# Seven attentions of a four-layer decoder: who writes the normalised rows, and when a residual and a context load are issued

## The chip, the cores and the metric

One core of one Trainium2 chip runs the whole program. The metric is the device time of one execution in microseconds (us). Five engines work side by side, each through its own instructions in their written order: TensorE (PE, with its weight loads shown as PEld), VectorE (DVE), ScalarE (ACT), GpSimd (POOL) and SyncE (SP, which issues DMA transfers). They meet only at semaphores: an instruction may wait until a count is reached, and everything written behind it on its engine waits too.

## The reference

A stack of four layers on 128 sequences of 64 tokens with 128 features; each layer has an attention, a cross-attention (keys and values from a context of the same size) and a feed-forward part, and after each of the twelve the sum with the input is normalised:

```
x = _layernorm(x + _L0_attn_ref(x, ...), axis=-1)
x = _layernorm(x + _L0_xattn_ref(x, ctx_1024, ctx_1024, ...), axis=-1)
...
def _layernorm(x, axis=-1, eps=1e-05):
    m = jnp.mean(x, axis=axis, keepdims=True)
    v = jnp.var(x, axis=axis, keepdims=True)
    return (x - m) / jnp.sqrt(v + eps)
```

Attention has 16 heads of 8 features in the stages that matter here: softmax(q k / sqrt(8) + mask) v, a projection, the residual sum, the layer norm above.

## The kernel before, in words

The 8192 tokens are 64 tiles of 128 rows (two sequences each), kept in `X` on the chip from start to end. Seven stages are built by one function, `attention`: `L0a`, `L0x`, `L1x`, `L1f`, `L2a`, `L2x`, `L3x` (the names are prefixes of the buffers in the profile). `grouped_attention`, the expert stages, the recurrent stage and the last stage are other functions.

`attention` is a software pipeline written by hand. For each engine it has a function `slot(T)`, and `long_pipeline` calls it for T = -6, -5, ... 64 and some more; the middle turns stand in a loop of four slots. In slot T each engine does its piece of several tiles: ScalarE, in this order, copies the turned output of tile T-4 (`OT`, L624; T-5 in `L3x`), copies projections (L634, L639), copies the turned probabilities of tile T-1 (`PT`, L645, twice), in even slots copies values (`VB`, L658, twice), in odd slots copies turned rows (`XT`, L617), then takes the exponential of tile T (`PR`, L670). TensorE makes the scores of T (L532) and projections (L495, L497), turns the probabilities of T-1 (L575) and multiplies them with the values (L588). L575 of slot T waits for the exponential of T-1 and for `OT` of slot T. VectorE takes the row maximum (L693), subtracts it (L712), and for older tiles divides (L719, L727), adds the residual (`RB`, L737), gathers mean and variance (L744, L723) and writes the finished rows of a pair of tiles into `X` (L775), once in two slots. GpSimd takes the variance to the power -1/2 (L417, L419), adds the bias to the residual rows (`XR`, L457) and copies rows.

Four things set the order around the change. `late` is 1 in `L0x`, `L1f`, `L2x`, and 0 elsewhere; where it is 1, VectorE begins a slot with the older tiles (`small`) and ends it with L775, so L737 of the next slot follows directly. Finished rows are written in odd slots in `L0a`, `L1x` and `L2a`, in even slots in the other four. `RB` has two buffers of a pair each, so L737 of a pair waits on the semaphore `out_rows` until the rows of the pair two before are written. And in `L0x` alone (`by_rows`) GpSimd turns rows and context rows by position (L364 to L376) before its residual piece, with the context loaded by SyncE (L321) behind four key transfers (L313) and ahead of two value loads (L331).

Of the kernel before, what the change touches and what calls it, by code (L numbers as in the profile page):

```python
# [10 lines left out]
P = 128  # L11
# [63 lines left out]
def pace(eng, S):  # L75


    eng.sem_inc(S["paced"].sem, 1)
# [61 lines left out]
def build(nc, io, out):  # L140
    ctx = ExitStack()
    with ctx:
# [74 lines left out]
        def attention(L, q, k, v, o, qs=None, ks=None, gq=None, gqs=None, gk=None, gks=None, bq=None, bqs=None, bk=None, bks=None, bo=None,  # L217
# [25 lines left out]
            rs = mem.sb("rs", [P, 2, 2, 2])  # L243
            st6o = mem.sb("st6o", [P, 2, 6])
# [52 lines left out]
            with nc.Block() as block:  # L297
                @block.sync
                def _(sp):
                    def slot(T):  # L300
# [6 lines left out]
                        K, N, R_ = T + 2, T + 4, T + 6  # L307
                        if K.ok:
# [5 lines left out]
                        if (turn_c or tally or by_rows) and R_.ok:  # L314

                            if by_rows:
                                made(sp, "rope_parts", 4 * R_.p - 6)
                            else:
                                made(sp, "means" if tally else "ctx_normed", R_.p - 1)
                            pace(sp, S)  # L320
                            sp.dma_start(CS[:, R_.u, :, :], io["ctx"][bass.ds(R_.p * 256, 256), :].rearrange("(t p) d -> p t d", p=P)).then_inc(parity_sem("rows_in", R_), 16)  # L321
# [23 lines left out]
                def _(g):  # L345
# [32 lines left out]

                    def mean_squares(p, src_, n, dst, read, done):
# [13 lines left out]
                    def slot(T):  # L393
# [33 lines left out]
                        if T.par == 1 and K.ok and qs is not None:  # L427

                            made(g, "o_q", K.p + 1)
                            made(g, "scores", 2 * K.p - 2)  # L430
                            nc.gpsimd.tensor_tensor(QT[:, K.u], RA[:, 1, 0], RA[:, 1, 1], ALU.add).then_inc(S["q_roped"].sem, 1)
                        N = T + 4
# [20 lines left out]
                        A = T - 3 - late  # L453
                        if A.par == 0 and A.ok and bias_row is not None:

                            made(g, "res", 2 * (A.p - 1))
                            nc.gpsimd.tensor_tensor(XR[:, A.u], X[:, bass.ds(A.t, 2), :], bias_row.unsqueeze(1).to_broadcast([P, 2, D]), ALU.add).then_inc(S["xres"].sem, 1)  # L457
# [155 lines left out]
                def _(act):  # L613
# [5 lines left out]
                    def slot(T):  # L619
# [51 lines left out]
                        if T.par == 1 and M.ok and turn_c:  # L671
                            rows_of_x(M)
                    long_pipeline(act, slot, drain, 12 if tally else 8)

                @block.vector
                def _(dv):
# [82 lines left out]
                    def slot(T):  # L759
# [1943 lines left out]
```

## Time and profile before

| what | value |
|---|---|
| median of 3 runs | 4216.63 us (4202.7 to 4217.4) |
| the profiled execution, its span | 4211.48 us, 4209.7 us |
| PE, PEld busy | 3651.9 us (87%), 2696.4 us (64%) |
| DVE busy | 3220.5 us (77%) |
| ACT busy | 2222.7 us (53%) |
| POOL busy | 1732.6 us (41%) |
| mean granted TensorE clock | 0.919 of 2.4 GHz |

The shares are averages over stages with different limits, so each stage has to be read by itself. Matmul ends are modelled, so a TensorE shown as always busy need not be at its peak; whether it is, the starts of its groups tell. A row of the timeline merges neighbours of one line: its first number is the start, its second the time from the first start to the last end, and in brackets stands how long the engine had been idle and what ended that.

### The profile page before, as it was taken

The numbers are of one execution on the slowest core, as the hardware profiler recorded it, in microseconds if no ns is written. First come the engines' busy times: TensorE is split into PE (matmuls) and PEld (weight loads), VectorE is DVE, ScalarE is ACT, GpSimd is POOL, SyncE is SP. The second block draws the span as 40 slices with busy tenths as digits, with TensorE's granted clock in tenths as the row PEclk, the third lists the DMA queues.
The fourth block names the chain that finished last, engine by engine and source line by source line (L and its number), as shares of the span: only waits on it lengthen the run. The fifth ranks groups of instructions, "written<-read, shape, count | busy, mean of one in ns | idle before, by whom it ended". The sixth has DMA issues, their size and how long they took to land. (4 is left out here: it accounts for less than half of the span.)

```text
span 4209.7 us, 136015 instructions
## 1 busy us (share of the span) xinstructions
PE 3651.9 (87%) x47928; PEld 2696.4 (64%) x47928; DVE 3220.5 (77%) x7754; ACT 2222.7 (53%) x4048; POOL 1732.6 (41%) x2905
## 2 busy tenths in 40 slices
PE   8996886797999998998987939989989688779986
PEld 6774666465777775776766627767754344457764
DVE  7996886255898886887973479988977577769975
ACT  4665662344444444666862436658854455535553
POOL 4667874655431111223544423332223344435544
PEclk9998885899999999999996969999999788889998
DMA  2002112697000001110004820001112000000001
GB/s 77 28 27 78 56 58 70 179 264 195 18 15 2 0 0 35 44 42 16 16 21 142 244 59 15 14 15 35 33 43 64 13 0 0 1 21 24 24 14 40
DMA packets 306784, 214.71 MB, mean 51 GB/s; under 512 B 51664, under 2 KB 285136, under 8 KB 306384
## 3 DMA queue, kind: packets, MB, share of 16 engines
q1 hardware_dynamic: 246704, 162.31, 13.3%
q0 software_dynamic: 12288, 25.19, 2.0%
q10 hardware_dynamic: 47520, 23.60, 1.9%
q8 instruction: 169, 2.77, 0.3%
q14 instruction: 103, 0.84, 0.1%
HBM read 127.08 MB, written 54.53 MB: 43 GB/s over the span
## 5 line engine op out<-in xcount | busy, mean ns | idle before, releaser
L2375 POOL TENSOR_TENSOR L1a_rs<-L1a_ag,eps 128x1 f32<-128x1 f32 x64 | 13.0, 203 | 396.0 <-DVE L1a_ag L2540 396.0
L1016 POOL DMA_INDIRECT L0f_sorted_x<-X,L0f_IDX x128 | 122.9, 960 | 94.3 <-issue 34.1
L1435 DVE TENSOR_TENSOR L0f_G<-L0f_SG,L0f_psH 128x512 f32<-128x512 f32 x106 | 73.0, 689 | 115.4 <-ACT L0f_SG L1179 73.4
L2464 PE MATMUL L1a_psO<-rest_WO,L1a_OT 128*64 128x128 f32 x2048 | 126.0, 276 | 10.4 <-ACT L1a_OT L2489 8.0
L2398 PE MATMUL L1a_psF<-L1a_XT,rest_WQ 128*128 128x256 f32 x512 | 129.5, 386 | 0.7 <-DVE L1a_KT L2350 0.7
L2464 PEld LDWEIGHTS L1a_psO<-rest_WO,L1a_OT 128*64 128x64 f32 x2048 | 110.7, 137 | 29.7 <-ACT L1a_OT L2489 29.0
L2074 PE MATMUL L3a_psH<-L3a_UT,L3a_WG 128*128 128x512 f32 x128 | 80.9, 718 | 50.2 <-DVE L3a_G L2187 48.7
L1113 PEld LDWEIGHTS L0f_psO<-L0f_WB,L0f_G 128*128 128x128 f32 x848 | 103.6, 193 | 26.1 <-issue 26.1
L645 ACT ACTIVATE L3x_PT<-L3x_psP 128x512 f32<-128x512 f32 x128 | 69.5, 595 | 85.0 <-PE L3x_psP L575 85.0
L575 PE MATMUL L0x_psP<-W,L0x_PR 128*128 128x128 f32 x512 | 80.0, 301 | 31.6 <-ACT L0x_OT L624 21.5
L2398 PEld LDWEIGHTS L1a_psF<-L1a_XT,rest_WQ 128*128 128x128 f32 x512 | 92.6, 191 | 23.2 <-issue 10.0
L1441 DVE TENSOR_TENSOR L1m_YB<-L1m_psO,L1m_WB 128x512 f32<-128x512 f32 x37 | 25.3, 687 | 106.3 <-PE L1m_psO L1113 106.3
L2483 ACT ACTIVATE L1a_PR<-L1a_PR 128x1024 f32<-128x1024 f32 x64 | 67.6, 1057 | 73.9 <-DVE L1a_PR L2506 73.9
L645 ACT ACTIVATE L0a_PT<-L0a_psP 128x512 f32<-128x512 f32 x128 | 69.5, 595 | 65.8 <-PE L0a_psP L575 65.8
L1113 PE MATMUL L0f_psO<-L0f_WB,L0f_G 128*128 128x128 f32 x848 | 103.7, 276 | 0.0
L645 ACT ACTIVATE L2a_PT<-L2a_psP 128x512 f32<-128x512 f32 x128 | 69.5, 595 | 63.0 <-PE L2a_psP L575 63.0
L1039 POOL DMA_INDIRECT L0f_YG<-L0f_sorted_y,rest_IDY x80 | 77.2, 965 | 54.9 <-DMA L0f_sorted_y<-L0f_YB 28.2
L417 POOL TENSOR_TENSOR L1x_rs<-L1x_mv,eps 128x2 f32<-128x2 f32 x32 | 6.2, 195 | 226.6 <-DVE L1x_mv L723 226.6
L693 DVE TENSOR_REDUCE L0x_mx<-L0x_psS 128x16 f32<-128x1024 f32 x64 | 77.8, 1216 | 26.5 <-PE L0x_psS L532 26.0
L575 PEld LDWEIGHTS L0x_psP<-W,L0x_PR 128*128 128x128 f32 x512 | 64.6, 157 | 51.9 <-ACT L0x_PR L670 36.4
L2141 ACT ACTIVATE L3a_GG<-L3a_psH 128x512 f32<-128x512 f32 x64 | 36.6, 596 | 114.4 <-PE L3a_psH L2075 114.2
L2478 ACT ACTIVATE L1a_PT<-L1a_psP 128x512 f32<-128x512 f32 x64 | 38.2, 597 | 109.5 <-PE L1a_psP L2441 107.3
(685 smaller groups left out, 12964.9 us busy)
## 6 DMA issues: line engine op xcount, KB each, us to landing
L0f_WB<-in_w12a SPq DMA_DIRECT2D x53, 312.0 KB, 3.9
L0f_XB<-L0f_sorted_x SPq DMA_DIRECT2D x53, 256.0 KB, 4.0
L0f_sorted_y<-L0f_YB ACTq DMA_DIRECT2D x53, 256.0 KB, 4.2
L1m_WB<-in_w12b SPq DMA_DIRECT2D x37, 321.0 KB, 3.6
L1m_XB<-L1m_sorted_x SPq DMA_DIRECT2D x37, 256.0 KB, 4.0
L1m_sorted_y<-L1m_YB ACTq DMA_DIRECT2D x37, 256.0 KB, 4.1
L0x_VS<-in_ctx SPq DMA_DIRECT2D x64, 128.0 KB, 2.8
L0f_sorted_x<-L0f_AC SPq DMA_DIRECT2D x27, 256.0 KB, 3.8
```

The lines of the kernel that those rows point to most:

```text
L575: m = nc.tensor.transpose(psP[:, hb, j, :], PR[:, A.par, 2 * b:2 * b + 2, :].rearrange("p h k -> p (h k)"), ident)
L645: nc.scalar.activation(PT[:, A.par, 4 * hb:4 * hb + 4, :], psP[:, hb], ACT.Copy).then_inc(S[done].sem, 1)
L693: nc.vector.tensor_reduce(heads4(mx[:, T.par, :].unsqueeze(2))[:, :, :, 0], psSH, AX, ALU.max).then_inc(S["maxed"].sem, 1)
L1016: nc.gpsimd.indirect_dma_start(out=sorted_x[p][:, :], out_offset=bass.IndirectOffsetOnAxis(ap=IDX[:, k, t:t + 1], axis=0), in_=X[:, t, :], ...
L1039: nc.gpsimd.indirect_dma_start(out=YG[:, b % 4, k, t % TB, :], out_offset=None, in_=sorted_y[p][:, :], in_offset=bass.IndirectOffsetOnAxis ...
L1113: m = nc.tensor.matmul(psO[:, J % 2, t, :], G[0:f, J % 2, c, t * P:(t + 1) * P], WB[0:f, J % 4, at:at + D], start=c == 0, stop=c == 1)
L1435: nc.vector.tensor_tensor(G[0:f, J % 2, c, :], SG[0:f, c, :], up, ALU.mult).then_inc(S["g_ready"].sem, 1)
L2074: nc.tensor.matmul(psH[:, c % 2, 0, :], WG[:, c * D:(c + 1) * D], UT[:, A.u, :], start=True, stop=True)
L2398: m = nc.tensor.matmul(bank[:, 256 * j:256 * j + 256], WQ[:, 2 * k + j, :], XT[:, N.u, :], start=True, stop=True)
L2464: m = nc.tensor.matmul(psJ[64 * s:64 * s + 64, :], OT[:, s, c, :], WO[:, s, c, :], start=c == 0, stop=c == QC - 1, skip_group_check=True)
L2478: nc.scalar.activation(PT[:, 0:4, :], psP[:, 0], ACT.Copy).then_inc(S["pt_a"].sem, 1)
L2483: nc.scalar.activation(PR[:, T.par], PR[:, T.par], ACT.Exp, scale=scale).then_inc(S["probs"].sem, 1)
```

## The change

In all seven stages VectorE no longer writes the finished rows. Before, it did (row - mean) * rstd in two instructions per pair of tiles. Now it makes one small factor, `nb` = -mean * rstd, and ScalarE writes the rows as rstd * row + nb, in two instructions after the exponential of the same slot. `out_rows` is counted by ScalarE. In `L0x`, the residual piece of GpSimd moves ahead of the row turning, and the context load moves ahead of the key transfers, with a wait for two more parts of the turning.

```diff
@@ attention, SyncE
+                        if (turn_c or tally or by_rows) and R_.ok:
+                            if by_rows:
+                                made(sp, "rope_parts", 4 * R_.p - 4)
...
+                            sp.dma_start(CS[:, R_.u, :, :], io["ctx"][bass.ds(R_.p * 256, 256), :]...)
                         if K.ok:
                             made(sp, "k_roped" if ks is not None else "o_k", K.p + 1)
...
-                        if (turn_c or tally or by_rows) and R_.ok:
-                            if by_rows:
-                                made(sp, "rope_parts", 4 * R_.p - 6)
...
-                            sp.dma_start(CS[:, R_.u, :, :], io["ctx"][bass.ds(R_.p * 256, 256), :]...)
@@ GpSimd: the residual piece becomes a function, called before rope_rows in L0x, where it stood elsewhere
+                        if by_rows:
+                            residual(T)
                         N = T + 4
...
+                        if not by_rows:
+                            residual(T)
@@ ScalarE, at the end of slot(T)
+                        A = T - 6 - e - late
+                        if A.par == 1 and A.ok:
+                            made(act, "mean_out", A.p + 1)
+                            for a in range(2):
+                                m = nc.scalar.activation(xrow((A - 1 + a).t), RB[:, A.u, a, :], ACT.Identity, scale=rs[:, A.u, 1, a:a + 1], bias=nb[:, A.u, a:a + 1])
+                            m.then_inc(S["out_rows"].sem, 1)
@@ VectorE
                             made(dv, "rstd", A.p + 1)
-                            for a in range(2):
-                                xo = xrow((A - 1 + a).t)
-                                m = nc.vector.tensor_scalar(xo, RB[:, A.u, a, :], mv[:, A.u, a, 0:1], rs[:, A.u, 1, a:a + 1], ALU.subtract, ALU.mult)
-                            m.then_inc(S["out_rows"].sem, 1)
+                            made(dv, "out_rows", A.p - 1)
+                            nc.vector.scalar_tensor_tensor(nb[:, A.u, :], mv[:, A.u, :, 0], -1.0, rs[:, A.u, 1, :], ALU.mult, ALU.mult).then_inc(S["mean_out"].sem, 1)
```

ScalarE in `L2x`, before, around the exponential of an even slot (`VB` the values, `PR` the probabilities, `OT` the turned output, `QK` the queries):

```order
L658 ACTIVATE VB<-L2x_psF 64x32x8
L271 REGISTER_ALU
L670 ACTIVATE L2x_PR<-L2x_PR 128x1024 [waits shifted]
L271 REGISTER_ALU
L271 REGISTER_ALU [waits o_turned]
L624 ACTIVATE L2x_OT<-L2x_psP 128x128 [waits proj]
```

and now:

```order
L665 ACTIVATE VB<-L2x_psF 64x32x8
L272 REGISTER_ALU
L677 ACTIVATE L2x_PR<-L2x_PR 128x1024 [waits shifted]
L272 REGISTER_ALU
L685 ISA [waits mean_out]
L685 ACTIVATE X<-L2x_RB,L2x_nb,L2x_rs 128x128
L685 ISA
L685 ACTIVATE X<-L2x_RB,L2x_nb,L2x_rs 128x128
L272 REGISTER_ALU
L272 REGISTER_ALU [waits o_turned]
L631 ACTIVATE L2x_OT<-L2x_psP 128x128 [waits proj]
```

The two row instructions stand between the exponential and `OT` of the next slot.

VectorE in `L2x`, before, from the end of an even slot into the odd slot behind it (`mx` the maximum, `mv` mean and variance, `rs` rstd):

```order
L712 TENSOR_TENSOR L2x_PR<-L2x_psS,L2x_mx 128x1024 [waits turned_b,maxed]
L271 REGISTER_ALU
L775 ISA [waits rstd]
L775 TENSOR_SCALAR X<-L2x_RB,L2x_mv,L2x_rs 128x128
L775 ISA
L775 TENSOR_SCALAR X<-L2x_RB,L2x_mv,L2x_rs 128x128
L719 RECIPROCAL L2x_rden<-L2x_psB 128x16 [waits pv]
```

and now, as far as the next residual sum (`ON` the divided output, `RB` the sum with the residual rows `XR`):

```order
L726 TENSOR_TENSOR L2x_PR<-L2x_psS,L2x_mx 128x1024 [waits turned_b,maxed]
L272 REGISTER_ALU
L788 SCALAR_TENSOR_TENSOR L2x_nb<-L2x_mv,L2x_rs 128x2 [waits out_rows,rstd]
L733 RECIPROCAL L2x_rden<-L2x_psB 128x16 [waits pv]
L272 REGISTER_ALU
L737 BN_AGGR L2x_mv<-L2x_st 128x2 [waits bn]
L272 REGISTER_ALU
L272 REGISTER_ALU [waits recip]
L741 TENSOR_TENSOR L2x_ON<-L2x_psB,L2x_rden 128x128 [waits o_turned]
L272 REGISTER_ALU [waits proj]
L751 TENSOR_TENSOR L2x_RB<-L2x_psP,L2x_XR 128x128 [waits out_rows,xres]
```

Where L788 stands, two instructions of L775 stood; the sum `RB` waited for `out_rows` before too, but then VectorE counted it itself, a few instructions earlier in its own queue.

SyncE in `L0x`, before (`KB` the keys, `CS` the context rows that GpSimd turns, `VS` the context rows for the values):

```order
L313 DMA KB<-L0x_QK 32x256 [waits scores]
L313 DMA KB<-L0x_QK 32x256 x3
L271 ISA
L321 ISA [waits rope_parts]
L321 DMA L0x_CS<-in_ctx 128x2x128
L331 DMA L0x_VS<-in_ctx 64x4x128 [waits o_v]
L331 DMA L0x_VS<-in_ctx 64x4x128
```

and now:

```order
L316 ISA [waits rope_parts]
L316 DMA L0x_CS<-in_ctx 128x2x128
L272 REGISTER_ALU
L272 ISA [waits o_k]
L322 DMA KB<-L0x_QK 32x256 [waits scores]
L322 DMA KB<-L0x_QK 32x256 x3
L332 DMA L0x_VS<-in_ctx 64x4x128 [waits o_v]
L332 DMA L0x_VS<-in_ctx 64x4x128
```

The context load no longer stands behind the wait for `o_k` and four key transfers.

## Rows read from the trace of the kernel before

**Rows 1.** Busy time in L0x, L2x, L3x: stretch, us, PE PEld DVE ACT POOL, clock, DMA
```profile
400.00:620.00 220.00, 188.08 (x2916) 143.38 (x2921) 189.41 (x381) 141.29 (x263) 177.28 (x311) 0.89 0.19 57
...
2870.00:3070.00 200.00, 200.00 (x3491) 157.24 (x3475) 187.95 (x398) 163.14 (x325) 48.86 (x100) 1.00 0.11 33
3790.00:4030.00 240.00, 226.52 (x3384) 173.48 (x3383) 225.55 (x616) 135.23 (x264) 137.75 (x263) 1.00 0.08 24
```

**Rows 2.** Line L775: ns min/median/max, first and last start
```profile
L775 DVE TENSOR_SCALAR X<-L0x_RB,L0x_mv,L0x_rs x64: 329/576/982, 397.1 to 660.5; 128x128 f32 x48, 128x128 f32<-128x128 f32 x16
...
L775 DVE TENSOR_SCALAR X<-L2x_RB,L2x_mv,L2x_rs x64: 329/340/347, 2873.1 to 3104.5; 128x128 f32 x48, 128x128 f32<-128x128 f32 x16
```

**Rows 3.** Lines L1162, L1406 of the second expert stage; ns as above
```profile
L1162 ACT ACTIVATE X<-L1m_AC,L1m_nb,L1m_rt x64: 477/478/495, 2391.9 to 2506.2; 128x128 f32<-128x128 f32 x64
...
L1406 DVE SCALAR_TENSOR_TENSOR L1m_nb<-L1m_ag,L1m_rt x16: 148/152/162, 2385.2 to 2504.8; 128x4 f32<-128x4 f32 x16
```

**Rows 4.** Timeline of ACT in the second expert stage
```profile
2412.07 1.65 ACT L1162 ACTIVATE X<-L1m_AC,L1m_nb,L1m_rt 128x128 f32<-128x128 f32 x4 [2.67 <-DVE L1m_YB L1441]
```

**Rows 5.** Timeline of ACT and PE, one place each in L1x, L2a, L3x
```profile
1753.60 0.27 ACT L624 ACTIVATE L1x_OT<-L1x_psP 128x128 f32<-128x128 f32 x1
...
1754.19 1.04 PE L575 MATMUL L1x_psP<-W,L1x_PR 128*128 128x128 f32 x8
...
2660.47 0.27 ACT L624 ACTIVATE L2a_OT<-L2a_psP 128x128 f32<-128x128 f32 x1
...
2661.22 1.04 PE L575 MATMUL L2a_psP<-W,L2a_PR 128*128 128x128 f32 x8
...
3903.45 0.28 ACT L624 ACTIVATE L3x_OT<-L3x_psP 128x128 f32<-128x128 f32 x1
...
3903.86 1.04 PE L575 MATMUL L3x_psP<-W,L3x_PR 128*128 128x128 f32 x8
```

**Rows 6.** Timeline of PE, ACT, DVE in L2x, 2886 to 2895
```profile
2886.93 1.04 PE L575 MATMUL L2x_psP<-W,L2x_PR 128*128 128x128 f32 x8
...
2887.60 1.07 ACT L645 ACTIVATE L2x_PT<-L2x_psP 128x512 f32<-128x512 f32 x2
...
2889.53 1.06 ACT L670 ACTIVATE L2x_PR<-L2x_PR 128x1024 f32<-128x1024 f32 x1
...
2890.38 0.29 DVE L737 TENSOR_TENSOR L2x_RB<-L2x_psP,L2x_XR 128x128 f32<-128x128 f32 x1
...
2890.61 0.28 ACT L624 ACTIVATE L2x_OT<-L2x_psP 128x128 f32<-128x128 f32 x1
...
2891.05 1.04 PE L575 MATMUL L2x_psP<-W,L2x_PR 128*128 128x128 f32 x8
...
2893.50 1.06 ACT L670 ACTIVATE L2x_PR<-L2x_PR 128x1024 f32<-128x1024 f32 x1 [0.40 <-DVE L2x_PR L712]
...
2894.47 0.26 ACT L624 ACTIVATE L2x_OT<-L2x_psP 128x128 f32<-128x128 f32 x1
```

**Rows 7.** Line L670: ns, first and last start, in L0x and L2x
```profile
L670 ACT ACTIVATE L0x_PR<-L0x_PR x64: 1049/1057/1060, 363.4 to 649.6; 128x1024 f32<-128x1024 f32 x64
...
L670 ACT ACTIVATE L2x_PR<-L2x_PR x64: 1056/1057/1060, 2842.4 to 3093.9; 128x1024 f32<-128x1024 f32 x64
```

**Rows 8.** One wait in L0x, 400 to 620: us in total, times, longest
```profile
POOL L0x_RA L364 <- DMA L0x_CS<-in_ctx: 31.9, 24, 2.4
```

**Rows 9.** Timeline of ACT and DVE in L0x, 506 to 515
```profile
506.65 1.06 ACT L670 ACTIVATE L0x_PR<-L0x_PR 128x1024 f32<-128x1024 f32 x1
...
507.15 0.28 DVE L737 TENSOR_TENSOR L0x_RB<-L0x_psP,L0x_XR 128x128 f32<-128x128 f32 x1
...
507.61 0.26 ACT L624 ACTIVATE L0x_OT<-L0x_psP 128x128 f32<-128x128 f32 x1
...
510.26 1.06 ACT L670 ACTIVATE L0x_PR<-L0x_PR 128x1024 f32<-128x1024 f32 x1 [0.43 <-DVE L0x_PR L712]
...
514.34 1.06 ACT L670 ACTIVATE L0x_PR<-L0x_PR 128x1024 f32<-128x1024 f32 x1
```

More of the change, by code:

```diff
@@ L243, in attention @@
             rs = mem.sb("rs", [P, 2, 2, 2])
+            nb = mem.sb("nb", [P, 2, 2])
             st6o = mem.sb("st6o", [P, 2, 6])
@@ L307, in slot @@
                         K, N, R_ = T + 2, T + 4, T + 6
+                        if (turn_c or tally or by_rows) and R_.ok:
+                            if by_rows:
+                                made(sp, "rope_parts", 4 * R_.p - 4)
+                            else:
+                                made(sp, "means" if tally else "ctx_normed", R_.p - 1)
+                            pace(sp, S)
+                            sp.dma_start(CS[:, R_.u, :, :], io["ctx"][bass.ds(R_.p * 256, 256), :].rearrange("(t p) d -> p t d", p=P)).then_inc(parity_sem("rows_in", R_), 16)
                         if K.ok:
@@ L313, in slot @@
                                 sp.dma_start(KB[b:P:HQ, K.u, b, :, :].rearrange("p s k -> p (s k)"), KT[b:P:HQ, K.u, :]).then_inc(parity_sem("keys_in", K), 16)
-                        if (turn_c or tally or by_rows) and R_.ok:
-                            if by_rows:
-                                made(sp, "rope_parts", 4 * R_.p - 6)
[L318 to L321, printed above, removed]
                         if keymask and N.ok:
@@ L377, in rope_rows, with residual @@
                                                     RA[:, n, 0].rearrange("p (g b d) -> p g b d", g=8, d=HD), r, ALU.mult).then_inc(S[done].sem, 1)
+                    def residual(T):
+                        A = T - 3 - late
+                        if A.par == 0 and A.ok and bias_row is not None:
+                            made(g, "res", 2 * (A.p - 1))
+                            nc.gpsimd.tensor_tensor(XR[:, A.u], X[:, bass.ds(A.t, 2), :], bias_row.unsqueeze(1).to_broadcast([P, 2, D]), ALU.add).then_inc(S["xres"].sem, 1)
                     def mean_squares(p, src_, n, dst, read, done):
@@ L452, in slot @@
                                 nc.gpsimd.tensor_tensor(keep[0][:, bass.ds(N.t, 2), :], xin, keep[1].unsqueeze(1).to_broadcast([P, 2, D]), ALU.add)
[L453 to L457, printed above, removed]
+                        if not by_rows:
+                            residual(T)
                         Z, Y = T + 4, T - 9
@@ L787, in _ @@
                     long_pipeline(dv, slot, drain, 12 if tally else 8)
-            S.advance(dict.fromkeys(("xs", "rstd", "var_eps", "out_rows", "f_k", "o_k", "o_v"), PAIRS))
+            S.advance(dict.fromkeys(("mean_out", "xs", "rstd", "var_eps", "out_rows", "f_k", "o_k", "o_v"), PAIRS))
             S.advance(dict.fromkeys(("f_tx", "f_q", "f_v", "o_tx", "o_q"), PAIRS), not by_rows)
```

## The prediction, made before the changed kernel ran

> **What bounds the kernel now.** I read the busy time of the attention stages by window first, then the timeline of single slots, then the lines that the change touches. In the steady part of the fifth cross stage L2x, TensorE is busy 200.0 of 200 us at full clock; in L3x 226.5 of 240; only in L0x it is idle for a seventh of the time (188.1 of 220) and its granted clock falls to 0.89 of 2.4 GHz on average [rows 1]. VectorE is busy 94% in L2x and L3x, ScalarE 82% and 56% there [rows 1]. A share does not say who waits, so the timeline has to. The reader is to see in it a ring that TensorE and ScalarE run: the exponential (L670), the copy of the turned output (L624), TensorE's turning of the probabilities (L575), its copy (L645), the next exponential. In L2x, L575 starts 0.16 us after the end of L624 (2890.61 + 0.28 to 2891.05), in L3x 0.13 us after it; in L1x 0.32 and in L2a 0.48 us [rows 5, 6]. So ScalarE's end of slot is on the path nearly everywhere. The places of L1x and L2a are the odd slots, that of L3x and L2x the even one: those where the change puts its two instructions.
>
> **What ScalarE gains, and its price.** The same operation (Identity with scale and bias per row, 128x128, from SBUF into X) is in the kernel already, in the expert stage: 478 ns [rows 3]. Four in a row take 1.65 us [rows 4], so one starts (1.65 - 0.478)/3 = 0.39 us after the other: a pair keeps ScalarE for 0.78 us and its rows are there 0.87 us after it starts. There are 32 pairs in a stage; the first are written in slot 7 or 8, and what is written after slot 63 is followed by no L575, which leaves about 28 pairs per stage whose price can fall on the ring.
>
> **L0a, L1x, L2a, L3x.** Here VectorE does the residual sum late in its slot, long after the rows that it waits for, so only ScalarE's own queue counts: L624, and L575 behind it, come 0.78 us later, less the rest between the two that is no handover. How long a handover is I bound by the shortest rest that rows 5 and 6 show, 0.13 us, and by nothing; I take the middle, 0.065. L2a: 0.78 - (0.48 - 0.065) = 0.36 us per pair, over 28 pairs 10 us. L1x: 0.78 - (0.32 - 0.065) = 0.52, 15 us. L0a runs the same order on both engines and I give it the mean of the two, 12 us. L3x: 0.78 - 0.065 = 0.71, 20 us. Together 57; with a handover of 0.13 or of nothing it is 65 or 50. TensorE does not make it up: behind L575 its work is back to back up to the next one. What VectorE saves is no help, since the exponentials behind it are not late for its sake there.
>
> **L1f, L2x.** Here a second wait comes in. VectorE begins the odd slot with the residual sum L737, which needs the buffer whose rows ScalarE now writes at the end of the even slot just before. Before, VectorE had written them itself. Queued behind L737 are the statistics, the maximum and the subtraction of that slot, and so the next exponential. The ring becomes: even exponential to the place of L624, 1.08 us (2889.53 to 2890.61); both row instructions, 0.87; L737 to the odd exponential, 3.12 (2890.38 to 2893.50); exponential to L624, 0.97; L624 to L575, 0.44 (2890.61 to 2891.05); L575 to L645, 0.67 (2886.93 to 2887.60); L645 over the value copies to the even exponential, 1.93 (to 2889.53) [rows 6]. The sum is 9.08 us. A pair takes (3093.9 - 2842.4)/31.5 = 7.98 us now [rows 7]. If the row instruction can follow the exponential after 0.97 us, as in the odd slot, it is 8.97. I take 9.02: 1.04 more, 29 us per stage, 58 for both (L1f runs the same code on these engines). If the wait of L737 hid, only 0.78 - 0.065 would be left, 20 per stage; that is the low end, and 31 the high one.
>
> **L0x.** The same ring, by its own rows: 0.96 (506.65 to 507.61), 0.87, L737 to the odd exponential 3.11 (507.15 to 510.26), odd to even exponential 4.08 (to 514.34) [rows 9]: 9.02 us. But a pair takes (649.6 - 363.4)/31.5 = 9.09 us there already [rows 7], since GpSimd waits for the context rows, 31.9 us in 24 waits [rows 8], and others behind it; where that does not disturb, two even exponentials are 7.69 us apart (506.65 to 514.34) [rows 9]. The two moves of the change are made for that wait: the load no longer stands behind the key transfers and their wait for L630, though it now waits for all four parts of the turning two pairs before, which are long done by then. The moved residual piece (one instruction of GpSimd) stands ahead of the row turning instead of behind it; what is queued behind it is the turning, which had been waiting for the load. So the moves are worth up to 9.09 - 7.69 = 1.40 us per pair, 39 us, and the ring of ScalarE and VectorE takes it all back: 9.02 against 9.09, which I set to nothing. Below it could be -39 (rows hidden, load in time), above +39 (the load still late by as much, on top of the ring). VectorE's own instruction is dearer there, 576 ns against 340 [rows 2], but it leaves a queue that then waits for ScalarE.
>
> **The rest.** VectorE loses two instructions of 340 ns and gains one like L1406, 152 ns [rows 2, 3], all beside other work. At the end of a stage the last rows come by one engine more, 0.15 + 0.87 us instead of two times 0.34, some 0.4 us with a handover, 3 us for seven stages.
>
> **A rule of the skill.** Row 3 has 478 ns for one such instruction on ScalarE, row 2 has 340 on VectorE. The Trainium skill, ScalarE: Activation LUTs, Rules for kernel authors, says that plain multiplications and additions belong on VectorE, and budgets about 0.3 us plus 0.83 ns per element for an ACTIVATE. For 128 elements that is an estimate of 0.41 us, 0.07 below the measured one; by it some 190 pairs would each lose up to 0.14 us less, and the sum would be about 27 us smaller. The measured duration decides.
>
> **Sum.** 57 + 58 + 0 + 3 = 118 us. On the profiled execution's 4211.5 us that is 4329.5; the median of the runs is 5 us above the profiled one, so I predict 4335.
>
> **Rivals.** *VectorE is the bound.* For it: its 94% in L2x and L3x [rows 1]. Then each pair would gain 2 x 0.34 - 0.15 = 0.53 us, in L0x 2 x 0.576 - 0.15 = 1.0, over 28 pairs 89 + 28 = 117 us: 4100. Against it: TensorE is never idle in L2x [rows 1], and the even exponential there starts only when the copies before it on ScalarE are through. *ScalarE hides its rows.* It has 18 to 44% idle time [rows 1]; if its rows fell into that, six stages would stay and L0x would gain its 39 us: 4178. Against it: engines run in order, and the idle time lies before L645, not behind the exponential. *TensorE's clock falls too.* In the new gaps TensorE would be idle for 1.0 of 9.0 us in L1f and L2x, and 0.7 us more per pair in L3x. It kept full clock in L3x at 94% busy and not in L0x at 85% [rows 1]. If these three stages ran at 0.89 as L0x did, TensorE's 8 us per pair would take 12% more, 1 us; with between half and all of that on the path, 42 to 84 us more: about 4395. This rival ends on the same side. The one that turns the sign is the second or first; the point from which it decides is whether L624 is late behind the rows by more than the rest shown in rows 5 and 6.
>
> **How the numbers follow.** The forecast has 0.78, the lower clock 0.13, hidden rows 0.05, VectorE as the bound 0.04. The forecast's own range, with 50 to 65, 40 to 62 and -15 to +20 for L0x, is 4293 to 4365; to hold 8 in 10 with the lower clock I take 4285 to 4400. About 0.5%, 21 us, is what a measurement of this kernel can tell from no change. Faster: the two cases, 0.08, of which a little stays within; within 0.5%: 0.02, with a rest of the low end; slower: 0.90.
>
> **What would show it.** In the changed profile: two row instructions of about 0.48 us in ScalarE between exponential and output copy; idle time of TensorE before the turning of the probabilities, ended by ScalarE's output copy, in all seven stages; in L1f, L2x and L0x idle time of VectorE before the residual sum, ended by ScalarE's row instruction, of about 1 us in each pair; a pair in L2x of about 9.0 us, in L2a about 0.4 longer than now; GpSimd's wait for context rows in L0x gone, and the stage no shorter. It is wrong if the output copy follows the exponential as early as now, if a pair in L2x stays near 8.0 us, or if L0x becomes clearly shorter.

## The result

The changed kernel takes 4370.95 us (median of 8 runs, 4362.56 to 4379.92) against 4212.01 before (median of 8, 4195.59 to 4217.4): 1.0381 times as long, 95% interval 1.0362 to 1.0400. The forecast was 4335 with a range from 4285 to 4400, and 118 us more in the sum; it came to 157 us in the span (4366.9 against 4209.7). So the sign and the kind of the price were there, and a quarter of its size was not. The sections below are about that quarter too.

The page of the changed kernel, busy time by engine (us, share of the span, instructions):

```profile
PE 3707.5 (85%) x47928; PEld 2708.1 (62%) x47928; DVE 3135.3 (72%) x7530; ACT 2398.9 (55%) x4496; POOL 1735.3 (40%) x2905
```

VectorE lost 85 us of work, ScalarE gained 176, and the span grew by 157: engines that are both idle for a quarter or more of the time, so the shares say nothing of the cause. The stretches answer to [rows 1] (start and end, length, busy time of PE, PEld, DVE, ACT and POOL with their instructions, granted clock of TensorE, DMA share, GB/s); they are the steady parts of L0x, L2x and L3x:

```profile
400.00:660.00 260.00, 212.83 (x3256) 165.29 (x3254) 186.77 (x400) 177.78 (x346) 196.58 (x344) 0.88 0.18 54
2960.00:3200.00 240.00, 224.53 (x3783) 169.08 (x3782) 191.16 (x406) 197.22 (x402) 50.66 (x104) 1.00 0.10 30
3880.00:4120.00 240.00, 212.71 (x3126) 159.71 (x3124) 203.96 (x544) 140.05 (x283) 126.47 (x240) 1.00 0.07 23
```

In L2x TensorE was never idle before; now it is for 15.5 of 240 us, and VectorE fell from 94 to 80% busy. Each engine waits for the next. The exponentials answer to [rows 7] (durations in ns, then first and last start in us):

```profile
L677 ACT ACTIVATE L0x_PR<-L0x_PR x64: 1049/1057/1061, 381.2 to 683.8; 128x1024 f32<-128x1024 f32 x64
L677 ACT ACTIVATE L2a_PR<-L2a_PR x64: 1047/1057/1060, 2609.1 to 2915.0; 128x1024 f32<-128x1024 f32 x64
L677 ACT ACTIVATE L2x_PR<-L2x_PR x64: 1056/1057/1059, 2945.2 to 3222.4; 128x1024 f32<-128x1024 f32 x64
```

Read as in the prediction, a pair takes (683.8 - 381.2)/31.5 = 9.60 us in L0x instead of 9.09, and 8.80 in L2x instead of 7.98. The table does this for all seven stages and all kernels that were run. The medians of the experiments are of 4 runs each, and each ratio is to runs of the kernel before that were made beside them (medians 4204.9 to 4208.3 us). The other columns are of one profiled execution per kernel; those of e2 and e8 were the fastest of their four (4363.2 and 4439.2 us). The last column is the sum, over the seven stages, of the time from the start of the last exponential to the end of the last instruction on a buffer of the stage. In the two kernels these ends are, in the order of the table, 16.3, 11.3, 11.0, 14.1, 11.3, 11.0, 14.9 us before and 19.8, 14.8, 16.2, 18.3, 17.3, 14.3, 19.5 us after. One end differs by up to 3 us between two executions (L2a has the same instructions in e2 and took 14.5 us there), the sum by about 2.

| kernel | median us | ratio to before (95%) | L0a | L0x | L1x | L1f | L2a | L2x | L3x | ends |
|---|---|---|---|---|---|---|---|---|---|---|
| before | 4212.0 | | 9.42 | 9.09 | 9.23 | 8.04 | 9.35 | 7.98 | 10.74 | 89.9 |
| changed | 4371.0 | 1.0381 (1.0362 to 1.0400) | 9.87 | 9.60 | 9.72 | 8.83 | 9.71 | 8.80 | 11.51 | 120.2 |
| e1 moves only | 4176.9 | 0.9927 (0.9910 to 0.9943) | 9.42 | 7.96 | 9.24 | 8.04 | 9.34 | 7.98 | 10.74 | 89.9 |
| e2 rows only | 4381.1 | 1.0413 (1.0395 to 1.0430) | 9.86 | 9.72 | 9.72 | 8.82 | 9.69 | 8.78 | 11.51 | 118.1 |
| e3 no ring | 4350.0 | 1.0339 (1.0321 to 1.0356) | 9.94 | 9.13 | 9.94 | 8.57 | 9.88 | 8.53 | 11.62 | 115.0 |
| e4 behind copy | 4300.1 | 1.0221 (1.0203 to 1.0240) | 9.42 | 9.51 | 9.25 | 9.06 | 9.35 | 9.09 | 10.56 | 101.6 |
| e5 both | 4173.9 | 0.9934 (0.9910 to 0.9959) | 9.40 | 7.81 | 9.24 | 8.13 | 9.33 | 8.17 | 10.57 | 94.5 |
| e6 ends by VectorE | 4351.6 | 1.0357 (1.0331 to 1.0383) | 9.83 | 9.58 | 9.72 | 8.84 | 9.77 | 8.80 | 11.57 | 97.6 |
| e7 half each | 4306.8 | 1.0254 (1.0227 to 1.0281) | 9.77 | 8.65 | 9.63 | 8.49 | 9.66 | 8.46 | 11.53 | 108.9 |
| e8 mean early | 4449.9 | 1.0579 (1.0561 to 1.0596) | 10.97 | 9.72 | 9.71 | 8.83 | 9.70 | 8.79 | 13.13 | 108.6 |
| e9 half, mean early | 4377.3 | 1.0397 (1.0378 to 1.0416) | 11.15 | 8.62 | 9.37 | 8.59 | 9.37 | 8.53 | 13.12 | 99.5 |
| e10 by stage | 4165.2 | 0.9896 (0.9879 to 0.9912) | 9.41 | 7.77 | 9.24 | 8.01 | 9.34 | 7.98 | 10.57 | 90.3 |

From before to after, 31.5 times the difference of the pairs, taken from the unrounded starts, is 14.0, 16.3, 15.4, 24.8, 11.4, 25.8 and 24.4 us, 132 together. The ends add 30, which makes 162; the other stages between them came out 5 us shorter in these two executions.

The ring of the prediction in the timeline of the changed kernel, L2x, from an even exponential (L677) over the odd one to the turning of the probabilities behind it (start and time in us, in brackets the idle time before and what ended it):

```profile
3002.77 1.06 ACT L677 ACTIVATE L2x_PR<-L2x_PR 128x1024 f32<-128x1024 f32 x1
...
3003.74 0.86 ACT L685 ACTIVATE X<-L2x_RB,L2x_nb,L2x_rs 128x128 f32 x2
...
3004.62 0.28 ACT L631 ACTIVATE L2x_OT<-L2x_psP 128x128 f32<-128x128 f32 x1
...
3004.70 0.29 DVE L751 TENSOR_TENSOR L2x_RB<-L2x_psP,L2x_XR 128x128 f32<-128x128 f32 x1 [1.22 <-ACT X L685]
...
3004.96 1.09 PE L582 MATMUL L2x_psP<-W,L2x_PR 128*128 128x128 f32 x8 [0.50 <-ACT L2x_OT L631]
...
3007.74 1.06 ACT L677 ACTIVATE L2x_PR<-L2x_PR 128x1024 f32<-128x1024 f32 x1 [0.67 <-DVE L2x_PR L726]
...
3008.70 0.26 ACT L631 ACTIVATE L2x_OT<-L2x_psP 128x128 f32<-128x128 f32 x1
...
3009.02 1.09 PE L582 MATMUL L2x_psP<-W,L2x_PR 128*128 128x128 f32 x8
```

Two waits hang on the one pair of row instructions: TensorE waits 0.50 us for the output copy that stands behind them, and VectorE 1.22 us for the buffer that they read. The second comes back to ScalarE as 0.67 us before the odd exponential. Even to odd is 4.97 us; the prediction had 1.08 + 0.87 + 3.12 = 5.07.

Who waits for the row instructions, and what they wait for themselves (L685, us and times):

```profile
its engine sat idle before it (us, times) until:
  DVE L3x_nb L788: 16.2, 29
...
  DVE L2a_nb L788: 6.9, 4
...
who waited for it (us, times):
...
  DVE L1f_RB L751: 36.1, 29
  DVE L2x_RB L751: 35.4, 29
```

The last two are the predicted wait of the residual sum, about 1.2 us in 29 pairs. The first two are not in the prediction at all: ScalarE waits for the scaled mean (`nb`), in L3x in nearly every pair, in L2a four times, which are all at the end of the stage. There the timeline of the changed kernel reads (L2a, after its last exponential at 2914.96):

```profile
2916.62 0.88 ACT L685 ACTIVATE X<-L2a_RB,L2a_nb,L2a_rs 128x128 f32<-128x128 f32 x2 [0.60 <-DVE L2a_nb L788]
2917.41 0.26 ACT L631 ACTIVATE L2a_OT<-L2a_psP 128x128 f32<-128x128 f32 x1
...
2917.81 1.94 PE L582 MATMUL L2a_psP<-W,L2a_PR 128*128 128x128 f32 x8 [1.95 <-ACT L2a_OT L631]
...
2925.85 0.88 ACT L685 ACTIVATE X<-L2a_RB,L2a_nb,L2a_rs 128x128 f32<-128x128 f32 x2 [3.54 <-DVE L2a_nb L788]
...
2926.63 0.26 ACT L631 ACTIVATE L2a_OT<-L2a_psP 128x128 f32<-128x128 f32 x1
...
2927.03 0.45 PE L606 MATMUL L2a_psP<-W,L2a_ON 128*128 128x128 f32 x1 [1.93 <-ACT L2a_OT L631]
```

When no new tile comes, the only chain left is output copy, projection, residual sum, statistics, mean. ScalarE makes the output copy in it, and holds the copy of one tile back while it waits for the mean of an older one. And TensorE, idle for 1.95 us, then does the same eight matmuls in 1.94 us instead of the 1.06 to 1.09 of the steady parts: the granted clock is 0.50 there, its lower level, 1.2 GHz. From the last exponential to the end of a stage it was 0.74 to 0.89 on average before, in the seven stages, and is 0.50 to 0.62 now.

### The profile page after: what moved, and what is told of

Same layout as the page of the kernel before. It is cut to its first block and busy times, and to the rows that moved or that the text cites. A ratio compares the mean times of both kernels' runs of the same rounds, so it can differ in the third digit from the quotient of the medians.

```text
span 4366.9 us, 136636 instructions
## 1 busy us (share of the span) xinstructions
PE 3707.5 (85%) x47928; PEld 2708.1 (62%) x47928; DVE 3135.3 (72%) x7530; ACT 2398.9 (55%) x4496; POOL 1735.3 (40%) x2905
## 5 line engine op out<-in xcount | busy, mean ns | idle before, releaser
L1028 POOL DMA_INDIRECT L0f_sorted_x<-X,L0f_IDX x128 | 123.0, 961 | 94.5 <-issue 34.1
L707 DVE TENSOR_REDUCE L0x_mx<-L0x_psS 128x16 f32<-128x1024 f32 x64 | 77.7, 1215 | 27.5 <-PE L0x_psS L539 27.1
```

What stands on the lines that cost most here:

```text
L707: nc.vector.tensor_reduce(heads4(mx[:, T.par, :].unsqueeze(2))[:, :, :, 0], psSH, AX, ALU.max).then_inc(S["maxed"].sem, 1)
L1028: nc.gpsimd.indirect_dma_start(out=sorted_x[p][:, :], out_offset=bass.IndirectOffsetOnAxis(ap=IDX[:, k, t:t + 1], axis=0), in_=X[:, t, :], ...
```

## The experiments

### e1: the two moves alone

The kernel before, with the load of the context rows ahead of the keys and the residual piece ahead of the turning:

```diff
@@ SyncE
+                        if (turn_c or tally or by_rows) and R_.ok:
+                            if by_rows:
+                                made(sp, "rope_parts", 4 * R_.p - 4)
...
                         if K.ok:
@@ GpSimd
+                        if by_rows:
+                            residual(T)
                         N = T + 4
```

> The kernel before with the two moves of the second attention L0x alone; VectorE still writes all finished rows. Theory, that the rows on ScalarE carry the whole price and that the moves do what they were made for: GpSimd's 31.9 us of waiting for the context rows go, a pair of tiles in L0x falls from 9.09 us towards the 8.1 us that GpSimd's own work for a pair takes in a row (statistics, residual piece, turning of the rows), so 20 to 30 us less, 4182 to 4192 against 4212. Rival, that L0x is held by VectorE's statistics, for which GpSimd waits before it can turn the rows, and not by the load: the pair stays at 9.0 to 9.1 and the kernel at 4207 to 4217.

Measured 4176.9 us. Who waited in e1 for the context rows of L0x (us, times):

```profile
  POOL L0x_RA L364: 6.6, 1
```

And the stretch of e1 from 400 to 600 us, with the columns of the stretches above:

```profile
400.00:600.00 200.00, 172.01 (x3014) 132.53 (x3010) 191.49 (x399) 143.98 (x272) 181.79 (x317) 1.00 0.21 65
```

Of the waits for the context rows [rows 8] one is left, the pair takes 7.96 us, and 35 us are saved in this stage alone. The theory holds and was too timid: GpSimd's work for a pair is 181.79/200 x 7.96 = 7.2 us, not 8.1. TensorE's clock is 1.00 here, against 0.89 in [rows 1], so part of the saving may be the clock's; no run separates that. VectorE is 96% busy here; that it is the next bound is not shown, as taking its rows away gives only 0.15 us more per pair (e5). The edit on SyncE puts the context load ahead of the key transfers in L0a and L3x too, and their pairs stay at 9.42 and 10.74: the moves matter in L0x alone.

### e2: the rows alone

The changed kernel, with both moves undone:

```diff
-                                made(sp, "rope_parts", 4 * R_.p - 4)
+                                made(sp, "rope_parts", 4 * R_.p - 6)
...
-                        if by_rows:
-                            residual(T)
```

> The changed kernel without the two moves in L0x; ScalarE writes all rows. Theory, that the moves help by the same amount with either engine: L0x gets 20 to 30 us longer than in the changed kernel, pair 10.2 to 10.6 us, total 4390 to 4400. Rival, that in L0x the wait of VectorE's residual sum for ScalarE's rows leaves room for the late load, so that the moves are worth nothing there: pair 9.6 as in the changed kernel, total 4366 to 4376. Third, that the moves cost something next to the rows (the residual piece ahead of the turning delays it): pair 9.1 to 9.4, total 4355 to 4365. The other six stages have the same instructions as the changed kernel, up to where the transfers of context stand in SyncE's queue in L1f and L3x.

Measured 4381.1 us, L0x 9.72 us per pair. Who waited in e2 for the context rows (us, times):

```profile
  POOL L0x_RA L365: 63.5, 31
```

That is 2 us per pair, and yet the stage is only 0.12 us per pair longer than in the changed kernel. Beside ScalarE's rows the moves are worth 4 us in the stage (the medians lie 10 us apart, with intervals that overlap); beside VectorE's rows (e1) they are worth 35. The theory that they help alike has fallen; the rival is nearly it. So ScalarE's rows take back what the moves give, as predicted. Whether the ring does that, or the place of the rows in ScalarE's queue, this run does not tell; e3 to e5 do.

### e3: no buffer between the residual sum and ScalarE

```diff
-                            made(dv, "out_rows", J.p - 1)
-                            nc.vector.tensor_tensor(RB[:, J.u, J.par, :], psJ, res, ALU.add)
+                            nc.vector.tensor_tensor(xrow(J.t), psJ, res, ALU.add)
...
-                                m = nc.scalar.activation(xrow((A - 1 + a).t), RB[:, A.u, a, :], ACT.Identity,
+                                m = nc.scalar.activation(xrow((A - 1 + a).t), xrow((A - 1 + a).t), ACT.Identity,
```

> The changed kernel, but VectorE adds the residual into the row of X itself and ScalarE reads it there, so that VectorE's residual sum no longer waits for a buffer that ScalarE holds; the amount and the place of ScalarE's row instructions stay. Theory, that the wait of the residual sum carries most of the price in L1f, L2x and L0x: in L2x the exponential of the odd slot waits 0.67 us for VectorE, which goes, so the pair falls from 8.80 to 8.1 or 8.2, L1f the same, L0x by up to 1.0 us per pair; L0a, L1x, L2a and L3x stay within 3 us each. Total 4305 to 4335 against 4370. Rival, that ScalarE's own queue alone carries it (0.78 us per pair on the path in every stage with tight handovers): L1f and L2x lose no more than 3 us each, total 4355 to 4372.

Measured 4350.0 us, between theory and rival. L2x falls from 8.80 to 8.53, L1f from 8.83 to 8.57, L0x from 9.60 to 9.13. The timeline of e3 in L2x, again from the rows behind an even exponential:

```profile
3001.86 0.86 ACT L685 ACTIVATE X<-X,L2x_nb,L2x_rs  x2
...
3002.75 0.28 ACT L631 ACTIVATE L2x_OT<-L2x_psP 128x128 f32<-128x128 f32 x1
...
3003.08 1.09 PE L582 MATMUL L2x_psP<-W,L2x_PR 128*128 128x128 f32 x8 [0.50 <-ACT L2x_OT L631]
...
3005.07 1.07 ACT L677 ACTIVATE L2x_PR<-L2x_PR 128x1024 f32<-128x1024 f32 x1
```

The odd exponential no longer waits for VectorE, but TensorE's 0.50 us before the turning are still there. So of the 0.82 us in L2x 0.27 go with the wait of VectorE, and 0.55 stay, with the output copy still behind the rows: 17 us per stage, where the prediction had 20 for the case that the wait is hidden. L0a, L1x, L2a and L3x got 0.07 to 0.22 us per pair longer, which the edit brought itself: VectorE's statistics carry one more instruction ahead of them.

### e4: the same work behind the output copy

```diff
@@ ScalarE, slot(T)
                             nc.scalar.activation(OT[:, A.par, :], psOT, ACT.Copy).then_inc(S["ot"].sem, 1)
+                        A = T - 7 - e - late
+                        if A.par == 1 and A.ok:
+                            made(act, "mean_out", A.p + 1)
+                            for a in range(2):
...
                         if T.ok:
                             made(act, "shifted", T.t + 1)
...
-                        A = T - 6 - e - late
-                        if A.par == 1 and A.ok:
...
```

> The changed kernel with ScalarE's two row instructions put behind the copy of the turned output (L631) of the next slot instead of ahead of it; the same amount of work, the buffers unchanged. Theory, that the place decides and not the amount: TensorE's turning of the probabilities no longer waits for the rows, which run while it turns (0.87 us in L2a, 0.44 in L2x of idle ScalarE there). L0a, L1x, L2a, L3x give back most of their 65 us of steady loss (14, 15, 11, 24), and the wait for the mean in L3x goes; in L1f, L2x and L0x the residual sum of VectorE waits 0.25 us longer per pair, 8 us more each. Total 4320 to 4345. Rival, that ScalarE's amount decides: total within 10 us of 4370 or above it.

Measured 4300.1 us, better than either expected. In L2a the pair is back at (2875.6 - 2581.0)/31.5 = 9.35 us, as the exponentials of e4 show (duration in ns, first and last start):

```profile
L684 ACT ACTIVATE L2a_PR<-L2a_PR x64: 1047/1056/1059, 2581.0 to 2875.6; 128x1024 f32<-128x1024 f32 x64
```

L0a and L1x are as before the change too, with all the row instructions still on ScalarE: in these stages the place was the whole price. L3x is even shorter than before (10.56), and the ends gave back 19 of 30 us. L1f and L2x became longer, by 7 and 9 us as expected, for the buffer is handed back later (timeline of e4, L2x); L0x, for which the same was expected, became 3 us shorter:

```profile
3005.25 1.06 ACT L684 ACTIVATE L2x_PR<-L2x_PR 128x1024 f32<-128x1024 f32 x1
3006.33 0.28 ACT L631 ACTIVATE L2x_OT<-L2x_psP 128x128 f32<-128x128 f32 x1
3006.51 0.87 ACT L637 ACTIVATE X<-L2x_RB,L2x_nb,L2x_rs 128x128 f32 x2
...
3007.48 0.29 DVE L751 TENSOR_TENSOR L2x_RB<-L2x_psP,L2x_XR 128x128 f32<-128x128 f32 x1 [1.53 <-ACT X L637]
```

### e5: both, place and buffer

The edits of e3 (in L0x, L1f and L2x only) and of e4 together.

> The row instructions of ScalarE behind the output copy of the next slot, as in e4, and in L0x, L1f and L2x also the residual sum in the row of X itself, as in e3; the moves in L0x stay. Theory, that the rows then lie in time in which ScalarE waits for TensorE anyway: L0a, L1x, L2a, L3x as in e4 (9.42, 9.25, 9.35, 10.56 us per pair); L2x and L1f fall from 9.1 to 8.0 to 8.4, since e3's 8.53 still had TensorE waiting 0.5 us per pair for the output copy; L0x, which VectorE held at 7.96 in e1 with 1.09 us of rows per pair, to 7.6 to 8.2. Total 4185 to 4230 against 4212 before. Rival, that 0.78 us more work on ScalarE in these three stages holds them wherever it stands (it was busy 82% in L2x before): L2x and L1f at 8.5 to 8.8, total 4240 to 4270.

Measured 4173.9 us, with every row written by ScalarE; better than expected, with the pairs inside the expected ranges and the ends, which the expectation did not price, back at 94.5 us. L1f 8.13, L2x 8.17: of 25 us each, 3 and 6 are left. L0x goes to 7.81, by the exponentials of e5:

```profile
L684 ACT ACTIVATE L0x_PR<-L0x_PR x64: 1049/1057/1062, 361.7 to 607.6; 128x1024 f32<-128x1024 f32 x64
```

This is the control for the whole story. The amount of work on ScalarE is that of the changed kernel (4496 instructions in both, 2383.7 us busy against 2398.9), and 197 us are gone. It also shows that the two causes do not add up. In L0x, L1f and L2x the pairs are 9.13, 8.57 and 8.53 without the wait for the buffer (e3), 9.51, 9.06 and 9.09 with the rows behind the copy (e4), and 7.81, 8.13 and 8.17 with both: the wait and the place each hold the pair by themselves when the other is gone.

### e6: the ends of the stages by VectorE

```diff
+            emptying = lambda T: T.i is None and T.c >= 63
...
@@ ScalarE
-                        if A.par == 1 and A.ok:
+                        if A.par == 1 and A.ok and not emptying(T):
...
@@ VectorE
+                            if emptying(T):
+                                made(dv, "out_rows", A.p)
+                                for a in range(2):
+                                    m = nc.vector.tensor_scalar(xrow((A - 1 + a).t), RB[:, A.u, a, :],
...
```

> The changed kernel with the last three or four pairs of each stage, those whose slot is 63 or later, written by VectorE as before; all other rows by ScalarE at the changed place. Theory, that the 30 us which the ends of the seven stages grew come from ScalarE waiting there for the mean ahead of its output copies: from the last exponential to the end of the stage L2a falls from 17.3 back to 11 to 12, L1x from 16.2 to 11 to 12, all seven together lose 22 to 30 us, the pairs in the steady part stay within 0.05 us; total 4340 to 4350 against 4371. Rival, that the ends are longer because TensorE runs there at its lower clock, in the gaps that the whole change leaves, or since the stage runs out later on other engines: the ends lose less than 10 us, total 4360 or more.

Measured 4351.6 us. The seven ends sum to 97.6 us: 22.6 of the 30.3 are back, with the pairs where they were (largest change 0.06 us). What ScalarE's rows (L686 of e6) still wait for (us, times):

```profile
  DVE L3x_nb L795: 8.3, 25
  DVE L1x_nb L795: 0.5, 1
  DVE L2a_nb L795: 0.4, 1
```

So most of what the ends lost comes from ScalarE's rows and their wait there, as the theory said, and in L3x a third of a microsecond per pair stays in the steady part. The rival has a part in it: in L0a, L1x, L2a and L3x the ends are as long as before within 0.3 us and their granted clock is 0.77 to 0.83; in L0x, L1f and L2x they keep 1.8 to 3.1 us, and there it stays at 0.50 to 0.58.

### e7 and e9: one row each

```diff
@@ VectorE in e7
+                            nc.vector.tensor_scalar(xrow((A - 1).t), RB[:, A.u, 0, :], mv[:, A.u, 0, 0:1],
...
                             nc.vector.scalar_tensor_tensor(nb[:, A.u, :], mv[:, A.u, :, 0], -1.0,
```

> The changed kernel, but VectorE writes the first row tile of each pair as before and ScalarE only the second, at the changed place. Theory, that the price is ScalarE's own time there less the rest between the output copy and the turning behind it: 0.39 in place of 0.78 us per pair, so L2a 9.35 to 9.45 (rest 0.42), L1x 9.25 to 9.4, L0a 9.42 to 9.55, L3x 10.9 to 11.2 (changed: 9.71, 9.72, 9.87, 11.51); L1f and L2x 8.35 to 8.5 (changed 8.8). The ends of the stages stay long, since the mean is waited for as before. Total 4275 to 4310. Rival, that the price is the waiting for the mean and the handing back of the rows, of which one costs as much as two: more than two thirds of the price of each stage stays, total 4330 or more.

Measured 4306.8 us, inside the theory's range, but not for its reason: of the 64 us under the changed kernel 30 are L0x, which the expectation did not price (9.60 to 8.65, with the granted clock at 0.97 instead of 0.88), L1f and L2x lost two fifths of theirs (8.49, 8.46), while L0a, L1x, L2a and L3x kept more than two thirds of their price. By its numbers the rival holds there. The row that decides is what ScalarE's row instruction (L684 of e7) waits for in L2a (us, times):

```profile
  DVE L2a_nb L788: 13.0, 29
```

In the changed kernel it waited four times. VectorE's row, 0.3 us, stood ahead of the mean and ate what ScalarE saved. e9 puts the mean first.

> e7 again without its side effect: VectorE computes the scaled mean at the head of its slot and writes the first row tile of each pair at its end, with a signal of its own; ScalarE writes only the second tile, at the changed place, and does not wait for VectorE's row. In e7 VectorE's row stood ahead of the mean and made ScalarE wait 13.0 us in 29 waits in L2a. Theory, that the price in the steady part is ScalarE's time there, 0.39 instead of 0.78 us, less the rest: L2a 9.35 to 9.45, L1x 9.25 to 9.4, L0a 9.42 to 9.55, L3x 10.75 to 11.0, L1f and L2x 8.3 to 8.5. Total 4240 to 4275. Rival, that a handing over from VectorE to ScalarE and on costs as much for one row as for two: L0a, L1x and L2a stay above 9.6, total 4290 or more.

In total 4377.3 us, outside the theory, and L1f and L2x stay just above their 8.5 (8.59, 8.53). The rival's total of 4290 or more is met, but not for its reason: L0a and L3x became longer through the place of the mean (see e8). In L1x and L2a, where the mean at the head of VectorE's slot cost nothing in e8, the theory's numbers came (exponentials of e9):

```profile
L680 ACT ACTIVATE L1x_PR<-L1x_PR x64: 1048/1056/1069, 1666.1 to 1961.3; 128x1024 f32<-128x1024 f32 x64
...
L680 ACT ACTIVATE L2a_PR<-L2a_PR x64: 1047/1056/1058, 2595.0 to 2890.3; 128x1024 f32<-128x1024 f32 x64
```

9.37 us each: L2a's price falls from 0.36 to 0.02, L1x's from 0.49 to 0.14. That is ScalarE's time less the rest, as the prediction worked it: 0.39 - 0.42 is nothing, 0.39 - 0.26 is 0.13.

### e8: the mean at the head of VectorE's slot

```diff
@@ VectorE, slot(T): moved from the end of the slot to its head
+                            made(dv, "rstd", A.p + 1)
+                            made(dv, "out_rows", A.p - 1)
+                            nc.vector.scalar_tensor_tensor(nb[:, A.u, :], mv[:, A.u, :, 0], -1.0, rs[:, A.u, 1, :],
...
```

> The changed kernel, with VectorE computing the scaled mean (nb) at the head of its slot instead of at its end; ScalarE's two row instructions stay at the changed place. Theory, that in L3x and at the ends of all stages ScalarE waits for the mean only because VectorE reaches it last in its slot: the 16.2 us in 29 waits of L3x go, its pair falls from 11.51 to 10.95 to 11.1; the ends of the seven stages together, 30 us longer than before the change, give back 12 to 25 us; L0a, L1x, L2a, where the mean is there when the exponential ends, stay within 0.05 us per pair. Total 4328 to 4345 against 4371. Rival, that the mean is late because its inputs are (statistics behind the projection, the root on GpSimd): less than 10 us in all, 4361 or more.

Measured 4449.9 us, 79 more than the changed kernel: far from the theory, and the rival, which took the move for harmless, did not see the loss either. The ends gave back 12 us, the low end of the theory, but L3x and L0a grew by 51 and 35 us. What the mean (L779 of e8) on VectorE waits for (us, times):

```profile
  POOL L3x_rs L427: 59.5, 31
  POOL L0a_rs L427: 37.7, 27
```

In these two stages GpSimd has not taken the root by then, and now VectorE waits for it at the head of its slot, with the maximum queued behind. That does not make the root the cause of the late mean in the changed kernel. There VectorE waited for the root of L3x once, 1.1 us at the end of the stage, and in the steady part the mean starts 3.3 to 3.6 us after the root is done, with VectorE busy in between (timeline of the changed kernel, L3x):

```profile
3990.54 1.23 DVE L707 TENSOR_REDUCE L3x_mx<-L3x_psS 128x16 f32<-128x1024 f32 x1 [0.32 <-PE L3x_psS L539]
...
3991.43 0.70 POOL L427 TENSOR_TENSOR L3x_rs<-L3x_rs,half 128x2 f32<-128x2 f32 x1
...
3995.72 0.16 DVE L788 SCALAR_TENSOR_TENSOR L3x_nb<-L3x_mv,L3x_rs 128x2 f32<-128x2 f32 x1
...
3996.01 0.88 ACT L685 ACTIVATE X<-L3x_RB,L3x_nb,L3x_rs 128x128 f32 x2 [0.25 <-DVE L3x_nb L788]
```

The root is done 1.6 us after the slot's first instruction (L707) starts, and the mean follows 3.6 us later. So the rival is right for the head of the slot, where the root is not there yet, and the theory for its end, where the mean is late by its place in VectorE's queue. A place between the two was not tried.

### e10: the best of each stage

L0x as in e5, L3x as in e4, VectorE's rows as before in the other five.

> What came out best for each stage, put together: L0x with the moves, the rows by ScalarE behind the output copy and the residual sum in X; L3x with the rows by ScalarE behind the output copy; L0a, L1x, L1f, L2a and L2x with VectorE's rows as before. Theory, that the stages add up: L0x 7.81 us per pair (e5), L3x 10.57 (e5), the others as before, so 40 + 5 us less than before and none of e5's 9 us of loss and 3 us of longer end in L1f and L2x: 4160 to 4170. Rival, that e1 (moves alone) is as good, since what L0x and L3x gain on top is lost at the ends of these stages: 4172 to 4180.

Measured 4165.2 us, 1.0% under the kernel before and inside the theory's range. The stages add up: L0x 7.77, L3x 10.57, the rest as before.

## Why the prediction was right or wrong, point by point

- **The number.** The measured 4371 us lie inside the stated 4285 to 4400, but above the forecast's own 4293 to 4365 (its terms add up to 4294 to 4366). The room above that was left for a lower clock of TensorE in L1f, L2x and L3x, which did not come: the granted clock is 1.00 in all three. What filled it were the ends, 27 us more than forecast, and L0x, 16 more; L1f and L2x took 7 less, the four stages without the ring 8 more, the rest of the program 5 less. That the range held is in part luck.
- **The signs.** TensorE's wait for the output copy before the turning is there in all seven stages, from 18.3 us in L0a to 56.7 in L3x over a stage. GpSimd's waits for context rows in L0x went from 46.3 us in 31 times to 6.7 in one, and the stage is not shorter.
- **ScalarE's price per pair.** 0.78 us for the pair of instructions and 0.87 until the rows are there: L685 takes 0.86 to 0.88 in the timelines above and starts 0.97 after the exponential. Right. The estimate from the Trainium skill (ScalarE: Activation LUTs, Rules for kernel authors) of 0.41 us for one such instruction stays below the measured 477 to 485 ns (medians of the seven stages), as it did in [rows 3]; that budget is stated for a bias given by pointer, and here the scale is one too. The measured duration decides.
- **L0a, L1x, L2a: 12, 15, 10 us.** Measured 14.0, 15.4, 11.4. The step "0.78 less the rest that is no handover" is shown for L1x and L2a by e9 (half the work takes away all of L2a's price) and for all three by e4 (behind the copy it costs nothing).
- **L3x: 20 us.** Measured 24.4. The step missed a term: the rows wait for the mean, 8.3 us in the steady part by e6. The mean is late there by its place at the end of VectorE's slot, 3.3 to 3.6 us behind the root that it needs (see e8). How the 0.77 us per pair divide between that wait and ScalarE's queue stays open: e7, which halved the queue, lengthened the wait.
- **L1f, L2x: 29 us each by the wait of the residual sum.** Measured 24.8 and 25.8. The wait is there as told (35 us in 29 pairs), and the ring's sum is close: in the steady part of L2x a pair is 5.01 + 3.94 = 8.95 us (mean of 24 pairs), against 9.02 forecast. But the wait is not the price: taking it away alone gives back a third (e3), since ScalarE's queue then holds the pair at 8.53, and both have to go for the pair to come back to 8.17 (e5). Over the whole stage the steady 8.95 shows as less: the pairs at its start have no rows between them yet, hence 8.80.
- **L0x: 0.** Measured 16.3. This is the largest miss in the steady part, and a mis-sized term. Even to odd was forecast at 0.96 + 0.87 + 3.11 = 4.94 and is 5.01 (mean of the 24 pairs in the middle of the stage). Odd to even was taken as 4.08 from one pair of [rows 9]; the mean is 4.90, the median 4.23. The timeline of the changed kernel shows a long one:

```profile
566.17 1.06 ACT L677 ACTIVATE L0x_PR<-L0x_PR 128x1024 f32<-128x1024 f32 x1 [1.02 <-DVE L0x_PR L726]
...
566.38 1.16 PE L539 MATMUL L0x_psS<-KB,L0x_QK 32*64 32x256 f32 x16
...
568.38 1.18 PE L582 MATMUL L0x_psP<-W,L0x_PR 128*128 128x128 f32 x8
...
571.13 1.06 ACT L677 ACTIVATE L0x_PR<-L0x_PR 128x1024 f32<-128x1024 f32 x1
```

  The sixteen score matmuls take 1.16 us here and 0.69 at full clock, and the granted clock of the stage is 0.88. The same 24 pairs split by it: in 13 the clock is 1.00 from the odd to the even exponential, which takes 4.05 us on average, and the forecast 4.08 is met; in 11 it is below, 0.64 to 0.75, and that takes 5.90. So the whole excess sits in the slots at the lower level, 1.2 of 2.4 GHz, while the term was read from a slot at the higher one, though [rows 1] had 0.89 for the stage. The rival "TensorE's clock falls too" had looked for it in L1f, L2x and L3x, and there the clock stays at 1.00. That the clock is the cause, and not something else in these slots, is argued from the durations; it was not tried by itself.
- **The moves: up to 39 us, eaten by the ring.** e1 measures them at 35 us in the stage without ScalarE's rows, e2 at 4 with them, which fits the forecast. That the ring alone does it is not so: e3, without the wait for the buffer, still has 9.13 us per pair there, and e4, with the rows behind the copy, 9.51; only both together bring 7.81 (e5).
- **The ends: 3 us.** Measured 30: the largest miss. The step counted only the added latency of the last rows. It left out that ScalarE's rows wait in its own order, ahead of output copies that the end of the stage needs. e6 gives 22.6 us of it back. The prediction asked what is queued behind a waiting instruction for the residual sum on VectorE, and not for the rows on ScalarE.
- **The rivals.** VectorE was not the bound: it lost 85 us, and the kernel became longer. Once the rows stand right, taking them off VectorE is worth 5 us in L0x (e5 against e1), and L3x is 5 us shorter than before in e4, e5 and e10; why there no run tells. "ScalarE hides its rows" was wrong at the place of the change and right at another: its idle time lies before the copy of the turned probabilities, as the prediction said, and e4 put the rows there.

## What to carry to other kernels

Moving work to an engine with idle time pays only where its idle time is: look for the instruction that the engine waits ahead of, and put the new work directly in front of that wait, never between the end of a chain and its handover. For an instruction that is added to an in-order queue ask what it waits for itself, in the steady part and once the pipeline empties, and which buffer it now holds for another engine. And price a stage by the mean of its slots, not by one clean pair, when its granted clock is not 1.00.

## What the runs showed of the hardware

- The granted clock does not follow the busy share: L0x ran at 0.89 with TensorE busy 85% before [rows 1], and at 1.00 with 86% in e1; L3x at 1.00 with 89% after the change. In the changed kernel's L0x TensorE stands idle for 1.38 to 1.66 us ahead of the turning in each of the 24 pairs in the middle of the stage, and the clock falls behind 11 of them; in e1 it is 0.72 to 0.89 us, and the clock never falls.
- VectorE's row instruction takes 329 to 346 ns in L2x of e1 and 328 to 1098 in L0x, where GpSimd is 91% busy. The Trainium skill (SBUF — State Buffer, SBUF: two separate sides) says that VectorE, in its two-port modes or with two inputs from SBUF, and GpSimd share a pair of ports which one of them holds for a whole instruction. The longer rows in L0x would fit that; whether the row instruction is one of that kind, or something else makes it long, no run here separates.
